# A four-layer residual network on one core: Tanh, hid, y's moments, the output projection and x2 handed over in two parts

**Profiler page.** How to read it: one execution, slowest core, us unless ns; L and a number is a source line. 1 busy time by engine, 2 the same in 40 slices (tenths; PEclk the granted TensorE clock), 3 DMA queues, 4 the chain that set the end, 5 groups by cost and what they waited for, 6 DMA issues and landing times.

```text
span 462.5 us, 10671 instructions
## 1 busy us (share of the span) xinstructions
PE 393.4 (85%) x4444; PEld 235.3 (51%) x4444; DVE 339.4 (73%) x634; ACT 232.1 (50%) x340; POOL 178.3 (39%) x143
## 2 busy tenths in 40 slices
PE   5999787778789879987998799879887888899984
PEld 4698456445445545454545454545454445634532
DVE  1447759877996689778977887588748768986774
ACT  1011145883864668456854586467647657503010
POOL 3002999663134134413441334133513452344231
PEclk9999975869999999999999999999999999989996
DMA  6738999987668185827773656252536041423011
GB/s 226 300 106 212 260 261 304 255 229 239 134 184 240 68 221 149 233 88 192 179 211 109 175 151 174 102 137 96 145 130 161 28 136 47 120 69 91 1 46 45
DMA packets 93127, 72.34 MB, mean 156 GB/s; under 512 B 71443, under 2 KB 78679, under 8 KB 92695
## 3 DMA queue, kind: packets, MB, share of 16 engines
q1 hardware_dynamic: 88503, 54.07, 42.6%
q0 software_dynamic: 3424, 11.54, 7.6%
q10 hardware_dynamic: 1152, 6.05, 4.0%
HBM read 50.37 MB, written 21.27 MB: 155 GB/s over the span
## 4 chain that ended last, share of the span: by engine, by line
PE 54%; DVE 26%; issue 9%; ACT 6%; POOL 3%; DMA 1%; SPq 0%; DVEq 0%; POOLq 0%; ACTq 0%
PE ph L837 16%; PE pp L794 5%; PE ph L846 5%; PE ph L794 4%; PE pp L855 3%; PE pk L732 2%; DVE h L1751 2%; PE pk L837 1%; PE pp L865 1%; DVE xn L1855 1%; DVE hid L1785 1%; DVE stats L1801 1%; PE pp L1063 1%; DVE stats L1759 1%; PE pp L846 1%
## 5 line engine op out<-in xcount | busy, mean ns | idle before, releaser
L523 POOL TENSOR_TENSOR demod<-demod,neghalf 128x32 f32<-128x32 f32 x8 | 44.9, 5670 | 39.0 <-DVE demod L1584 39.0
L1271 ACT ACTIVATE bd<-kc,own 128x512 f32<-128x512 f32 x62 | 40.3, 717 | 0.0
L1260 ACT ACTIVATE bd<-kc,own 128x512 f32<-128x512 f32 x50 | 32.0, 720 | 0.0
L802 PE MATMUL pk<-ident,osb 128*128 128x128 f32 x128 | 21.2, 290 | 8.7 <-DVE osb L1663 4.9
L837 PE MATMUL ph<-tT,w 128*128 128x512 f32 x56 | 27.5, 636 | 1.0 <-DVE tT L1756 0.7
L846 PE MATMUL ph<-w,hid 128*128 128x256 f32 x112 | 27.9, 392 | 0.0
L837 PE MATMUL ph<-x2T,w 128*128 128x512 f32 x56 | 25.8, 604 | 0.0
L837 PE MATMUL ph<-hnT,w 128*128 128x512 f32 x56 | 25.7, 601 | 0.0
L560 POOL TENSOR_TENSOR attnT<-attnT,style 128x1024 f32<-128x1024 f32 x6 | 11.6, 1938 | 36.3 <-DMA attnT<-av_dram 36.3
L837 PE MATMUL ph<-xnT,w 128*128 128x512 f32 x56 | 25.2, 592 | 0.0
L794 PE MATMUL pp<-xT,kwT 128*128 128x512 f32 x48 | 22.2, 605 | 2.8 <-DVE xT L1702 2.8
(11 more groups left out here) (342 smaller groups left out, 946.9 us busy)
## 6 DMA issues: line engine op xcount, KB each, us to landing
up_gb<-up_dram SPq DMA_DIRECT2D x10, 512.0 KB, 8.6
xin<-in_x SPq DMA_DIRECT2D x8, 512.0 KB, 5.2
kt<-k_dram SPq DMA_DIRECT2D x8, 512.0 KB, 5.0
vt<-v_dram SPq DMA_DIRECT2D x16, 256.0 KB, 4.5
x1r<-x_dram SPq DMA_DIRECT2D x8, 512.0 KB, 7.5
av_dram<-av SPq DMA_DIRECT2D x8, 512.0 KB, 4.1
attnT<-av_dram SPq DMA_DIRECT2D x8, 512.0 KB, 4.0
down_gb<-down_dram SPq DMA_DIRECT2D x7, 512.0 KB, 6.0
```

The lines of the kernel that those rows point to most:

```text
L523: gp.tensor_tensor(q, q, neghalf[:, 0:4 * CB].rearrange("p (l a b) -> p l a b", l=2, a=2), ALU.pow).then_inc(gs_dem, 1)
L802: ins = tr(pk[:, o:o + 128], osb[:, h, 128 * i:128 * i + 128], ident[:, :])
L1260: fn(kb[:, h, :, 16 * b:16 * b + 16], kc[:, h, :, :], ACT.Copy, scale=own4[:, 0, b:b + 1]).then_inc(s, 1)
L1271: fn(vb[:, h, :, 16 * b:16 * b + 16], vc[:, h, :, :], ACT.Copy, scale=own4[:, 1, b:b + 1]).then_inc(s, 1)
```

**Old kernel.**

| | us |
|---|---|
| median of 3 runs | 466.31 |
| lowest, highest | 461.85, 473.34 |
| profiled execution, its own time | 464.3 |
| profiled execution, span in the trace | 462.5 |

**Task.**

```python
# L0: per-sample low-rank adapter, residual
up = relu(x @ w_down[b]) @ w_up[b]                  # 256 -> 64 -> 256
x = up + x
# L1: per-sample weight of rank 30, residual
x = x + x @ (U[b] @ V) + bias[b]
# L2: modulated attention, q = k = v, 16 heads of 16, residual
kx  = (x * style_k[b]) @ k_w.T * demod_k[b] + k_b
A   = softmax(kx_h @ kx_h.T / 4)                    # scores, Exp, quotients
att = A @ kx_h
x2  = x + (att * style_o[b]) @ o_w.T * demod_o[b] + o_b
# L3: six parts side by side, then an MLP, residual
xn  = layernorm(x2)
h1  = layernorm(xn * pw_g[id] + pw_b[id])           # gathered gains and shifts
h   = concat(h1, three more norms of xn's kind, memory, noise, resource vectors)
hid = silu(h @ int_W1 + b1)                         # Tanh: silu(z) = z/2 * (tanh(z/2) + 1)
y   = hid @ int_W2 + b2
out = x2 + layernorm(y) * int_g + int_be
```

**Modification.**

`hidden_last`, `tanh_half` and `hid_halves` hand the hidden layer over by halves of 128 features (one bank each). `outputs` signals y by halves of two row blocks, `y_moments` and `y_centred` follow these halves, and the output projection (`proj_out`) waits for, writes and signals one bank at a time. `x2_half` makes x2 by the same halves, and `x2_turn` starts on the first. Row turns (`turn`) wait for each row block of 128 rows instead of for all four. In the lists: on ScalarE `key_weights(1)` stands ahead of the first half of Tanh and one block of keys between the halves; on VectorE `sample_up` stands ahead of the product that makes `hnT`, and y's last sum is split, one row block ahead of the second half of x2 and three behind it. `step_v7`, `step_d7` and `step_e7` take the same helpers in the places of the old code, and semaphore counts follow (not shown).

```diff
@@ -831,6 +831,33 @@
                              stop=True)
                 ins.then_inc(s, 1)
 
+            def proj_out(dst, d, free=None):
+
+                for o in range(2):
+                    if free is not None:
+                        after(pe, free, 2 * (d - 1) + o, 2)
+                    for k in range(2):
+                        ins = mm(dst[:, 512 * o:512 * o + 512], owT[:, k, 128 * o:128 * o + 128], attnT[:, k, :],
+                                 start=(k == 0), stop=(k == 1))
+                    ins.then_inc(p_o, 1)
+
+            def x2_turn(d):
+
+                for f in range(2):
+                    after(pe, v_x2, 2 * d + f)
+                    for j in range(NT):
+                        q = D * j + 128 * f
+                        ins = tr(P23[:, q:q + 128], x2T[:, f, 128 * j:128 * j + 128], ident[:, :])
+                ins.then_inc(p_x2k, 1)
+
+            def hidden_last(e, bank=ph):
+
+                for o in range(2):
+                    for k in range(2):
+                        ins = mm(bank[:, 512 * o:512 * o + 512], w1[:, k, 128 * o:128 * o + 128], hnT[:, k, :],
+                                 start=False, stop=(k == 1), skip_group_check=True)
+                    ins.then_inc(p_hid, 1)
...
-            def outputs(h, bank=ph, src=hid):
-
+            def outputs(h, c=None, bank=ph, src=hid):
+
+                if c is not None:
+                    after(pe, v_hid, 2 * c + h)
                 mm(bank[:, 512 * h:512 * h + 512], ones3[:, :], b2_parts[:, :], start=True, stop=False, skip_group_check=True)
-                for j in (2 * h, 2 * h + 1):
-                    for k in range(2):
+                for k in range(2):
+                    if c is not None:
+                        after(pe, v_hid, 2 * c + max(h, k))
+                    for j in (2 * h, 2 * h + 1):
                         ins = mm(bank[:, D * j:D * j + D], src[:, k, 128 * j:128 * j + 128], w2[:, k, :], start=False,
                                  stop=(k == 1), skip_group_check=True)
-                return ins
-
-            def turn(dst, src, s):
+                ins.then_inc(p_y, 1)
+
+            def turn(dst, src, s, ready=None, c=0):
 
                 for j in range(NT):
+                    if ready is not None:
+                        after(pe, ready, 4 * c + j)
...
@@ -994,8 +1027,7 @@
                     if first(d):
                         small_tables()
                 if e is not None:
-                    after(pe, v_hn, e, 4)
-                    turn(P23, h1, p_hnT)
+                    turn(P23, h1, p_hnT, v_hn, e)
...
                     down(a, xT)
                 if e is not None:
                     after(pe, v_hT, e)
-                    hidden(0, hnT, p_hid, stop=True)
+                    hidden_last(e)
                 if v is not None:
                     after(pe, a_bk0, v, 6)
                     after(pe, a_av0, v - 1)
@@ -1013,9 +1045,8 @@
...
-                    after(pe, v_hid, e)
-                    outputs(0)
-                    outputs(1).then_inc(p_y, 1)
+                    outputs(0, e)
...
                 if d is not None and not first(d):
                     after(pe, g_ao, d)
                     if a is None:
-                        proj(P01, owT, attnT, p_o)
+                        proj_out(P01, d)
                     else:
-                        after(pe, v_yn, d - 1, 4)
-                        proj(ph, owT, attnT, p_o)
+                        proj_out(ph, d, v_yn)
...
@@ -1055,13 +1085,8 @@
                     u_sums(a, x0)
                 if d is not None:
                     after(pe, v_x0, min(d + 3, NC - 1), 2)
-                    after(pe, v_x2, d, 2)
                     after(pe, a_hnT, d - 1)
-                    for j in range(NT):
-                        for f in range(2):
-                            q = D * j + 128 * f
-                            ins = tr(P23[:, q:q + 128], x2T[:, f, 128 * j:128 * j + 128], ident[:, :])
-                    ins.then_inc(p_x2k, 1)
+                    x2_turn(d)
...
                 if d is not None:
                     if first(d):
                         pe.wait_ge(vs_last, 1)
-                    after(pe, v_o, d)
+                    after(pe, v_o, d, 2)
                     after(pe, v_yn, d - 1, 4)
                     hidden(4, x2T, p_hx, start=True)
...
-                    after(pe, v_xn, d, 4)
                     after(pe, v_x1, min(d + 3, NC - 1))
                     after(pe, v_hT, d - 1)
-                    turn(P01, xn, p_xnT)
+                    turn(P01, xn, p_xnT, v_xn, d)
...
+            def tanh_half(o, e, bank=ph):
+                after(act, p_hid, 2 * e + o)
+                fn(th[:, o, :], bank[:, 512 * o:512 * o + 512], ACT.Tanh, scale=0.5).then_inc(a_th, 1)
 
             def biased(p):
 
@@ -1358,15 +1370,17 @@
                     after(act, p_down, a)
                     fn(act0[:, :], P0[:, 0:N // 2], ACT.Relu).then_inc(a_act0, 1)
                 if e is not None:
-                    after(act, p_hid, e)
-                    fn(th[:, :, :], halves(ph[:, :]), ACT.Tanh, scale=0.5).then_inc(a_th, 1)
-                if v is not None and v > 1:
-                    key_weights(1, a_bk1)
+                    if v > 1:
+                        key_weights(1, a_bk1)
+                    tanh_half(0, e)
+                    if v > 1:
+                        key_blocks(1, 0, 1, a_bk1)
+                    tanh_half(1, e)
                 if v is not None:
                     after(act, v_sub0, v)
                     fn(es[:, 0, :], es[:, 0, :], ACT.Exp, scale=SCALE).then_inc(a_ex0, 1)
                 if v is not None and v > 1:
-                    key_blocks(1, 0, 4, a_bk1)
+                    key_blocks(1, 1, 4, a_bk1)
...
+
+            def hid_halves(e):
+
+                for o in range(2):
+                    after(ve_, a_th, 2 * e + o)
+                    stt(hid[:, o, :], th[:, o, :], 1.0, ph[:, 512 * o:512 * o + 512], ALU.add, ALU.mult).then_inc(v_hid, 1)
+
+            def y_moments(e, z):
+
+                after(ve_, p_y, 2 * e + z)
+                for j in (2 * z, 2 * z + 1):
+                    ve_.bn_stats(stats[:, 2, j, :], y[:, j, :]).then_inc(v_bn[2], 1)
+                after(ve_, v_bn[2], 2 * e + z, 2)
+                settled(ve_)
+                for j in (2 * z, 2 * z + 1):
+                    ve_.bn_aggr(mv[:, 2, j, :], stats[:, 2, j, :]).then_inc(v_mv[2], 1)
+
+            def y_centred(e, z):
+
+                after(ve_, v_mv[2], 2 * e + z, 2)
+                for j in (2 * z, 2 * z + 1):
+                    stt(yn[:, j, :], y[:, j, :], mv[:, 2, j, 0:1], last_gb[:, 0, :], ALU.subtract, ALU.mult).then_inc(v_yn, 1)
+
+            def y_summed(e, j0, j1):
+
+                after(ve_, v_yn, e, 4)
+                after(ve_, g_rs[2], e)
+                after(ve_, g_x2b, e)
+                for j in range(j0, j1):
+                    stt(yn[:, j, :], yn[:, j, :], rstd[:, 2, j:j + 1], x2k[:, j, :], ALU.mult, ALU.add).then_inc(v_yr, 1)
+
+            def x2_half(d, f, bank):
+
+                after(ve_, p_o, 2 * d + f)
+                tt(by_batch(tmp_o[:, f, :]), by_batch(bank[:, 512 * f:512 * f + 512]),
+                   per_batch(demod[:, 1, f, :], 128, d), ALU.mult).then_inc(v_o, 1)
+                after(ve_, v_o, 2 * d + f)
+                after(ve_, d_x1r, d, 16)
+                stt(x2T[:, f, :], tmp_o[:, f, :], cols[:, 6 + f:7 + f], x1r[:, f, :], ALU.add, ALU.add).then_inc(v_x2, 1)
...
@@ -1767,22 +1820,24 @@
                     for j in range(NT):
                         ts(h1[:, j, :], h1[:, j, :], mv[:, 1, j, 0:1], rstd[:, 1, j:j + 1], ALU.subtract, ALU.mult
                            ).then_inc(v_hn, 1)
+                    if a is not None:
+                        sample_up(a)
                     after(ve_, a_hnT, e)
                     after(ve_, p_cg, e)
                     tt(hnT[:, :, :], hnT[:, :, :], halves(P01), ALU.mult).then_inc(v_hT, 1)
                 if d is not None and first(d):
                     small_tables()
                 if a is not None and a > 2:
-                    sample_up(a)
+                    if a == 3:
+                        sample_up(a)
                     if 3 < a < NC - 1:
                         sample_down(a + 1)
                 if d is not None and first(d):
                     table_rows()
                     table_parts()
                 if e is not None:
-                    after(ve_, a_th, e)
-                    after(ve_, p_y, e - 1)
-                    stt(hid[:, :, :], th[:, :, :], 1.0, halves(ph[:, :]), ALU.add, ALU.mult).then_inc(v_hid, 1)
+                    after(ve_, p_y, e - 1, 2)
+                    hid_halves(e)
                 if v is not None:
                     after(ve_, p_s0, v)
                     shift(0, v, v_max0, v_sub0)
@@ -1796,33 +1851,20 @@
                     after(ve_, p_back0, v - 1)
```

(90 more changed lines are left out.)

36 lines of the change are left out of this document (14 added, 22 removed).

**Forecast.** TensorE carries the chain and stands still 22.7 us for work handed over whole. Five steps at 2.5 us give 12.5, plus about 1.5 elsewhere: 466.3 - 14 = 452; expected 453 us, between 446 and 461.

**Outcome.** Faster: a run takes 3.9% less time than it did.

The changed kernel takes 446.17 us (median of 4 runs, 445.99 to 446.42) against 465.28 us before (461.85 to 473.34): a ratio of 0.9613, 95% interval 0.9555 to 0.9671. It is 19.1 us faster. The ratio leaves out the run of 473.34 us, which lies over 1.5% above the fastest of its kernel; without it the median before is 464.26 us and the gain 18.1. The profiled executions have spans of 462.5 and 443.9 us, 18.6 us apart.

A forecast was written before the change was run, and what follows sets the result against it.

The forecast's parts named there:

- faster by over 2%: Whole kernel: the outcome given chance 0.76, against 0.20 for within 2% and 0.04 for slower.
- the sum: Steady step: hid 1.3, y 1.2, x2 1.0, h 0.4, less 0.6 and 0.8, giving 2.5 us; five steps 12.5.
- hid, predicted 1.3 us a step: Tanh and hid: only two halves, about 1.1 us, follow the last hidden matmuls, covered by scores matmuls; saves 1.3 us.
- y and the projection, predicted 1.2 us: Output projection: moments start on one half, first half needs two centred rows, not four; 1.2 us a step in sum.
- x2, predicted 1.0 us: After the projection: first half of x2 is made under the projection's second half, worth about 1.0 us a step.
- y's late sum: VectorE after x2: three quarters of y's sum hold back the copy to x2k, taking back some 0.6 us.
- The turns of h by row block, predicted 0.4 us: TensorE before the last hidden matmuls: cutting the wait at the turns of h saves 0.4 us a step.
- The splits, predicted 0.8 us a step: VectorE: about ten more, shorter instructions a step; 0.8 us a step is subtracted for the splits.
- VectorE, called almost full from hid to the next xn: VectorE from hid to next xn: almost full, so not all of the gain arrives.
- The slower rival: VectorE sets the step's pace; extra instructions and late y sums delaying x2k outweigh the halves: 470 us; slower has 0.04.
- 1.5 for them and the first projection: Last steps and first projection: about 1.5 us gained beyond the 12.5 of the five steps.
- The copies in pauses, predicted to cost nothing: ScalarE idle 3.24 us before Tanh, VectorE 4.53 before hid: copies and sample_up placed there cost nothing.

**Why the prediction was right, and which of its sizes were off.**

**The cause.** The kernel became 19.1 us faster (465.28 to 446.17 us) because TensorE, which carries the chain, no longer stands still for whole tiles of Tanh and hid, of y's centred rows and of x2. In a steady step its idle time fell from 5.0 to 1.9 us at unchanged busy time (42.1 and 42.0 us), and the step from 47.07 to 43.83 us. With these three hand-overs made whole again (y's last sum ahead of x2 with them), and the new places and the row turns kept, the kernel took 464.69 us and its steady steps 47.1 to 47.5 us, the times of before. With all instructions split but every wait a wait for the whole, it took 479.29 us. So it is the earlier hand-over that brings the time, not the splitting and not what stands elsewhere in the lists.

**Direction and time.** The prediction gave 453 us, between 446 and 461, and faster by over 2%. The time, 446.17 us, lies 0.17 us inside the lower edge: the direction and the mechanism held, and the gain was under-sized, 13.3 us against 19.1. The steady steps are only a part of that: a steady step at full clock gained 3.24 us where the sum had 2.5. But the five steps put at 12.5 us became only 11.6 us shorter in the traces, as the first of them lost more to the clock than it gained, and the total went past the sum by 3.3 us in the last steps and 2.2 at the start, of which the change explains only a part (below). That the range still holds the time is partly luck.

**hid, predicted 1.3 us a step.** It held. In the trace y's first matmul comes 1.40 us earlier for it; with Tanh and hid made whole alone, the wait of 1.5 us came back and the step grew by 1.0 to 1.15 us. The last halves end 1.36 us behind the hidden matmuls (forecast 1.1), under the scores, y's bias matmul and y's products with the first half, so TensorE does not wait for them.

**y and the projection, predicted 1.2 us.** The projection starts 1.63 us earlier. Made whole alone, y cost only 0.78 us a step, though a wait of up to 1.8 us came back. The reason shows on VectorE: with y whole it waits 0.95 us for the projection, with y in halves it does not wait and takes up x2 late. The three parts cost 2.2 us a step singly and 3.1 to 3.3 together, so about 1 us is saved by several parts jointly and none of them can be priced alone to better than that.

**x2, predicted 1.0 us, less 0.6 for y's late sum.** The net of 0.4 us is about right: 0.24 us in the trace, 0.35 us a step with x2 whole alone. The two terms were not measured apart. That y's late sum holds back the copy is in the trace: the turns of x2 end at 301.83 us, and the copy to x2k starts at 302.39, when the sum is done. What the prediction did not have is that the same sum (1.27 us for three row blocks) also stands ahead of `u`, the input of the next small sums: there TensorE now waits 1.11 us a step. Its stands at x2, 1.33 us before the change, are 1.43 us after it; the halves of x2 moved the wait, and with x2 whole it is 1.8 to 1.9 us.

**The turns of h by row block, predicted 0.4 us.** The last hidden matmuls start 0.26 us earlier. With the three other parts whole and these turns kept by block, the steady steps were as before (47.12 against 47.07 us), so alone they bring nothing.

**The splits, predicted 0.8 us a step: the term that was mis-sized most.** The prediction counted about ten more instructions a step for VectorE. The windows have two more (68 and 70: hid and the first product of x2, each now in halves). VectorE became busier by 0.7 us a step (35.53 to 36.22 us); with sample_up back in its old place it was 35.91, so 0.3 of the 0.7 belongs to that move (its first product took 1.62 us in the new place and 1.22 in the old one) and 0.4 to the halves. At the marks only 0.29 us of the step is given back. Together with y's 0.4 us more than forecast, this makes the 0.74 us by which a steady step beat the sum; hid adds 0.1, x2 and h take 0.3 off. The halves are cheap only where the hand-over hides them: with every wait whole again, the same instructions left TensorE idle 7.0 us a step, 1.7 more than before the change.

**VectorE, called almost full from hid to the next xn.** That reading was right in the main, and it bounds the gain. VectorE is idle for 7.6 of the 43.8 us of a steady step, but between its last wait after hid and the end of `u` (the input of the second layer's small sums, made after x2) it is busy 12.59 of 13.13 us and waits for nobody; 1.11 of TensorE's remaining 1.87 us of idle time are a wait for it. The slower rival, in which this makes the kernel slower than before (470 us), fails: the five steps lost 17.5 us of TensorE's idle time (2.8, 3.8, 3.5, 3.1 and 4.2).

**What the sum did not have: the granted clock.** In the first step with all chunks the clock was 0.90 against 1.00 before, and matmuls took 4.6 us more; that step became 1.8 us longer. This is not fixed by the halves: the changed kernel with y whole, and the one with the copies in their old places, had 1.00 in that step and took 45.90 and 45.09 us for it instead of 49.88. At the end it went the other way: 0.94 to 1.00 and 0.87 to 0.96 in the last two steps, 3.1 us less busy time. The last three steps together gained 4.8 us, of which 2.4 are idle time; the prediction had 1.5 for them and the first projection. The start of the program is 2.2 us shorter in the profiled execution after, but 3.15 us are already there at 80 us, before the changed code runs (the matmuls of the keys start at 79.83 instead of 82.98 us); that is no effect of the change. Behind it about 1 us is lost again: the first projection waits 2.70 us instead of 1.32 and takes 5.37 us instead of 3.67 (clock 0.83 from 110 to 120 us). The sum of the two traces is then 2.2 - 1.8 + 13.4 (second to fifth step) + 4.8 = 18.6 us.

**The copies in pauses, predicted to cost nothing.** Right. With key weights, key block and sample_up back in their old places and the halves kept, the kernel took 444.16 us, no slower than 446.17; its steady steps were even 0.15 to 0.19 us shorter. ScalarE had been idle 3.24 us ahead of Tanh. The pause that sample_up moved into is another than the one named: VectorE was idle 2.24 us ahead of the product that makes `hnT`, and the 4.53 us ahead of hid lay behind sample_up already.

**Still open.** The kernel with x2 whole took 7 us more than the changed one, while its steady steps explain 0.35 us each. In its profiled execution some later stretches had a lower clock; that this explains all 7 us was not shown. What VectorE's stretch without a pause would give if y's last sum stood behind `u` was not run.

**What to carry to other kernels.**

List the waits of the engine that carries the chain, by what they wait for and how often, and ask of each whether the first half of the tile would do and whether other work already stands between the two halves; here 22.7 us of such waits were listed, all in five steps, and TensorE's idle time in these steps fell by 17.5. Then list the waits again: here one of them had moved to another place. A split has to come with the split wait: the same instructions with whole waits were 14 us slower than the kernel before. The added instructions fall on an engine with slack; look for that slack in the stretch where they stand and not over the whole step. VectorE had 7.6 us of it a step and none between y and `u`, and there the gain of the parts stopped adding up.

**What the hardware showed that was not expected.**

The granted clock of a steady step could not be read off the length of TensorE's stands. In the kernel before, stands of 1.34, 1.46 and 1.33 us in a step left it at 1.00. With split instructions and whole waits the three stands were 1.55, 1.86 and 1.97 us, and the clock was 0.93, 0.93 and 0.97 in three steps running, a mix of the two levels of 1.2 and 2.4 GHz: eight matmuls of 128x256 took 3.63 us instead of 1.99, eight of 128x512 5.37 instead of 3.67. But in the first step of that same kernel the projection took 3.67 us behind the same stand, and the changed kernel with y whole or x2 whole had stands of 1.80 and 1.94 us in steps at 1.00:

```profile
162.38 3.67 PE L840 MATMUL ph<-attnT,owT 128*128 128x512 f32 x8 [1.86 <-DVE h L1748]
203.03 3.67 PE L840 MATMUL ph<-attnT,owT 128*128 128x512 f32 x8 [1.80 <-DVE h L1756]
```

(The first row is of the kernel with whole waits, the second of the one with y whole.) Nor does it take a new stand: the low clock of after's first full step comes behind one of 1.17 us that the kernel before has too, without a loss. The kernel with whole waits had the most idle time in a step of all kernels here, 7.0 us; whether that is the cause was not tested. The Trainium skill, "TensorE: Matmul & The Clock Gate", section "Part 1: The HAM clock gate", says that the gated clock is 1.2 GHz, that activity releases it, and that the number of slow matmuls at the start varies between runs of one kernel. The trace agrees with a level near half speed: the 64 small matmuls of the values took 1.94 us in after's first full step and 1.10 in before's.

A split costs little where the halves run back to back: two half Tanh took 1.09 us against 1.02 for the whole one, two half hid products 1.28 against 1.22. Apart they take 597 and 686 ns each, 0.17 and 0.15 us more than the whole. The Trainium skill, "Perfetto Trace Analysis", section "Optimizing Scalar/DVE Operations", puts the data-access overhead of one instruction at about 125 ns for VectorE on PSUM and says that breaking up instructions may let work finish sooner when such an engine is not saturated but leaves gaps on others. The trace shows 0.15 us apart and 0.06 back to back for the first. The second held here with split waits (465.28 to 446.17 us) and not without them (479.29).
